# The first normalisation's moments on ScalarE in place of VectorE, in a gated cross-attention and expert kernel

### What does this kernel compute?

```python
# x (4, 1024, 256) f32, ctx (4, 64, 256), mask (4, 1024, 64); H = 256, 16 heads of 16, 8 experts of 1024
def _layernorm(x, axis=-1, eps=1e-05):
    m = jnp.mean(x, axis=axis, keepdims=True)
    v = jnp.var(x, axis=axis, keepdims=True)
    return (x - m) / jnp.sqrt(v + eps)

# cross-attention: queries from the rows, keys and values from the 64 rows of context
qh, kh, vh = split(q @ Wq.T + bq), split(k @ Wk.T + bk), split(v @ Wv.T + bv)
scores = where(mask == 0, -1e9, qh @ kh.T / sqrt(16))
attn = merge(softmax(scores) @ vh) @ Wo.T + bo

# experts: each row goes to the expert of its largest sigmoid
route = sigmoid(x @ Wr + br); max_prob = max(route); max_ind = argmax(route)
ffn = (gelu(x @ W1[e]) @ W2[e]) * max_prob      # e = max_ind of the row

x = x + tanh(g_xattn) * attn(_layernorm(x), ctx, ctx, mask)
x = x + tanh(g_ffn) * ffn(_layernorm(x))
```

### What does the change do?

VectorE's statistics and aggregation over each block's rows (4 of each a block) are gone, also from within the route. ScalarE instead makes four passes of four activations over a block: a copy whose accumulator output is the row's sum, the centring with the negated mean as bias, a square of the centred rows whose accumulator output is the sum of squares, and the scaling. The first two results go through GpSimd: the negated mean ahead of the centring, and epsilon and the power -0.5 ahead of the scaling. The order on ScalarE changes too: the sum of the next block stands at the end of a step (that of block 0 at the start of the first), the centring ahead of the first sums, the square ahead of the second exponentials, the scaling behind them. On GpSimd the scale stands behind the key masks. The next load of rows waits for the centring rather than for the scaling. Left out here: the names of semaphores and the calls of `route` in the closing steps, which lose their first argument.

```diff
@@ -230,8 +230,9 @@
         miT = [sb(f"miT{i}", [SK, BLK], i32, A) for i in range(2)]
         mb = [sb(f"mb{i}", [P, T, SK], bf16, A) for i in range(2)]
         mx = [sb(f"mx{i}", [SK + NH, BLK], f32r, A) for i in range(2)]
-        st = sb("st", [P, T, 6], f32, A)
-        mv = sb("mv", [P, T, 2], f32, A)
+        sx = sb("sx", [P, T], f32, A)
+        sq = sb("sq", [P, T], f32, A)
+        junk = sb("junk", [P, T, H], f32, A)
         ve = sb("ve", [P, T], f32, A)
         rs = sb("rs", [P, T], f32, A)
         nm = sb("nm", [P, T], f32, A)
@@ -403,7 +404,7 @@
 
                 def load_x(n):
 
-                    wait(sp, s["xn_ready"], T * (n.k - 1))
+                    wait(sp, s["x_centred"], T * (n.k - 1))
                     sp.dma_start(xt[n.h][:], x_v[n.k]).then_inc(x_in[n.h], 16)
 
                 def load_masks(n):
@@ -593,12 +594,17 @@
                     wait(pool, steps, b.k + 1)
                     pool.tensor_tensor(result, eps_out[:], half_exp[:], ALU.pow).then_inc(done_, 1)
 
-                def norm1_scales(n):
-                    wait(pool, s["stat_ready"], T * (n.k + 1))
+                def norm1_mean(n):
+                    pool.wait_ge(s["x_summed"], T * (n.k + 1))
                     wait(pool, s["x_centred"], T * n.k)
-                    pool.tensor_scalar(nm[:], mv[:, :, 0], -1.0, None, ALU.mult).then_inc(s["negated"], 1)
+                    pool.tensor_scalar(nm[:], sx[:], -1.0 / H, None, ALU.mult).then_inc(s["negated"], 1)
+
+                def norm1_scale(n):
+                    pool.wait_ge(s["x_squared"], T * (n.k + 1))
+                    pool.tensor_scalar(ve[:], sq[:], 1.0 / H, EPS, ALU.mult, ALU.add).then_inc(s["eps1"], 1)
                     wait(pool, s["xn_ready"], T * n.k)
-                    rstd(n, mv, ve, rs[:], s["stat_ready"], s["rstd_ready"], s["eps1"])
+                    pool.wait_ge(s["eps1"], n.k + 1)
+                    pool.tensor_tensor(rs[:], ve[:], half_exp[:], ALU.pow).then_inc(s["rstd_ready"], 1)
 
                 def keys(m):
 
@@ -665,11 +671,13 @@
                     if a is not None:
                         token_masks(a)
                     if n is not None:
-                        norm1_scales(n)
+                        norm1_mean(n)
                     if c is not None:
                         bias_rows(c)
                     if a is not None:
                         key_masks(a)
+                    if n is not None:
+                        norm1_scale(n)
                     if c is not None:
                         norm2_scale(c)
                     if b is not None and a is None:
@@ -745,16 +753,34 @@
                     act.wait_ge(s["wo_in"], 16 * 4)
                     act.activation(tgt[:], tg[:], ACT.Tanh).then_inc(s["setup_act"], 1)
 
-                def norm1(n):
+                def x_sum(n):
+                    act.wait_ge(x_in[n.h], 16 * (n.m + 1))
+                    wait(act, s["negated"], n.k)
+                    wait(act, s["x_squared"], T * n.k)
+                    for t in range(T):
+                        act.activation(junk[:, t, :], xt[n.h][:, t, :], ACT.Copy, accum_out=sx[:, t:t + 1])\
+                           .then_inc(s["x_summed"], 1)
+
+                def x_centre(n):
 
                     act.wait_ge(s["negated"], n.k + 1)
                     wait(act, s["xT_done"], HC * n.k)
                     for t in range(T):
                         act.activation(xn[:, t, :], xt[n.h][:, t, :], ACT.Identity, bias=nm[:, t:t + 1])\
                            .then_inc(s["x_centred"], 1)
+
+                def x_square(n):
+                    wait(act, s["eps1"], n.k)
+                    act.wait_ge(s["x_summed"], T * (n.k + 1))
+                    for t in range(T):
+                        act.wait_ge(s["x_centred"], T * n.k + t + 1)
+                        act.activation(junk[:, t, :], xn[:, t, :], ACT.Square, accum_out=sq[:, t:t + 1])\
+                           .then_inc(s["x_squared"], 1)
+
+                def x_scale(n):
                     act.wait_ge(s["rstd_ready"], n.k + 1)
                     for t in range(T):
-                        act.wait_ge(s["x_centred"], T * n.k + t + 1)
+                        act.wait_ge(s["x_squared"], T * n.k + t + 1)
                         act.activation(xn[:, t, :], xn[:, t, :], ACT.Copy, scale=rs[:, t:t + 1])\
                            .then_inc(s["xn_ready"], 1)
 
@@ -822,6 +848,8 @@
                     act.activation(warmed[:, n:n + 1], padding[:, 0:1], function)
 
                 def step(n, a, b, c, d):
+                    if n is not None and n.k == 0:
+                        x_sum(n)
                     if b is not None and b.h == 0:
                         place_values(b.m)
                     if b is not None:
@@ -830,14 +858,18 @@
                         q_hi(a)
                     if a is not None and a.k == 0:
                         gates()
+                    if n is not None:
+                        x_centre(n)
                     if b is not None:
                         sums(b, 0)
                     if d is not None:
                         route_exp(d)
                     if n is not None:
-                        norm1(n)
+                        x_square(n)
                     if b is not None:
                         exps(b, 1)
+                    if n is not None:
+                        x_scale(n)
                     if b is not None and b.k == LAST.k:
                         warm(ACT.Gelu, 0)
                     if c is not None:
@@ -852,6 +884,8 @@
                         maxima(a)
                     if n is not None:
                         xn_copy(n, 1)
+                    if n is not None and n.k + 1 < NBLK:
+                        x_sum(Blk(n.k + 1))
 
                 run_blocks(step)
 
@@ -1006,23 +1040,7 @@
                     su.add(dve.tensor_scalar(bo_b[:], bo_r, tgt[:, 0:1], None, ALU.mult))
                     su.end()
 
-                lnc = Chain(dve, s["stats1"], T)
                 ln2c = Chain(dve, s["stats2"], T)
-
-                def x_ready(n):
-                    dve.wait_ge(x_in[n.h], 16 * (n.m + 1))
-                    wait(dve, s["stat_ready"], T * n.k)
-                    lnc.begin(n.k)
-
-                def x_stats(n, t):
-                    lnc.add(dve.bn_stats(st[:, t, :], xt[n.h][:, t, :]))
-
-                def x_moments(n, t):
-                    if t == 0:
-                        wait(dve, lnc.sem, lnc.base + T)
-                        wait(dve, s["negated"], n.k)
-                        wait(dve, s["eps1"], n.k)
-                    dve.bn_aggr(mv[:, t, :], st[:, t, :]).then_inc(s["stat_ready"], 1)
 
                 def q_lo(a, c):
                     dve.wait_ge(s["q_hi"], HC * a.k + c + 1)
@@ -1077,15 +1095,7 @@
 
                 rch = Chain(dve, s["chain_route"], 8)
 
-                def route(n, c):
-
-
-                    def stats(t):
-                        if n is not None:
-                            x_stats(n, t)
-
-                    if n is not None:
-                        x_ready(n)
+                def route(c):
                     rch.begin(c.k)
                     dve.wait_ge(s["zT_done"], c.k + 1)
                     dve.wait_ge(s["rstd2_ready"], c.k + 1)
@@ -1094,18 +1104,14 @@
                         pay[c.k % NB][:, :, C_RSTD].unsqueeze(2).broadcast_to([P, T, E]), ALU.mult))
                     dve.tensor_tensor(z[:], z[:], br_b[:].unsqueeze(1).broadcast_to([P, T, E]), ALU.add)\
                        .then_inc(s["z_ready"], 1)
-                    stats(0)
                     dve.wait_ge(s["ez_ready"], c.k + 1)
                     rch.add(dve.tensor_scalar(e1[:], ez[:], 1.0, None, ALU.add))
                     rch.sync()
                     rch.add(dve.reciprocal(pr[:], e1[:]))
-                    stats(1)
                     rch.sync()
                     rch.add(dve.tensor_reduce(pm[:], pr[:], AX.X, ALU.max))
-                    stats(2)
                     rch.sync()
                     rch.add(dve.tensor_tensor(eq[:], pr[:], pm[:].unsqueeze(2).broadcast_to([P, T, E]), ALU.is_equal))
-                    stats(3)
                     rch.sync()
                     rch.add(dve.tensor_tensor(w_[:], eq[:], prio[:].unsqueeze(1).broadcast_to([P, T, E]), ALU.mult))
 
@@ -1117,9 +1123,6 @@
                     dve.tensor_tensor(onehot[:, 0:T, :], w_[:], wm[:].unsqueeze(2).broadcast_to([P, T, E]),
                                       ALU.is_equal).then_inc(s["onehot_ready"], 1)
                     rch.add(dve.tensor_scalar(tokid[:], tokid[:], float(BLK), None, ALU.add))
-                    if n is not None:
-                        for t in range(T):
-                            x_moments(n, t)
                     rch.sync()
                     rch.end()
 
@@ -1153,13 +1156,6 @@
                         for t in range(T):
```

(23 more changed lines are left out.)

### Where does the old version spend its time?

How to read it: one execution, slowest core, us unless ns; L and a number is a source line. 1 busy time by engine, 2 the same in 40 slices (tenths; PEclk the granted TensorE clock), 3 DMA queues, 4 the chain that set the end, 5 groups by cost and what they waited for, 6 DMA issues and landing times.

```text
span 477.4 us, 8678 instructions
## 1 busy us (share of the span) xinstructions
PE 436.5 (91%) x3054; PEld 343.8 (72%) x3054; DVE 377.5 (79%) x705; ACT 301.1 (63%) x471; POOL 205.5 (43%) x197
## 2 busy tenths in 40 slices
PE   4898999998989897979998999999999999999991
PEld 3444555454545453558898999999999999899991
DVE  3766979899999898896868769778878697788860
ACT  4456657565646543366467777777787777877850
POOL 7493325282828271462743432241443324424231
PEclk9999999999999999999999999999999999999996
DMA  6356030413112021593578666859839678497400
GB/s 190 119 161 217 3 110 1 112 45 112 56 56 91 0 91 54 152 337 103 177 241 300 210 220 198 284 176 332 274 125 318 213 218 301 146 350 233 124 14 11
DMA packets 56331, 77.26 MB, mean 162 GB/s; under 512 B 9162, under 2 KB 47179, under 8 KB 56288
## 3 DMA queue, kind: packets, MB, share of 16 engines
q1 hardware_dynamic: 52272, 65.51, 42.7%
q0 software_dynamic: 4016, 11.20, 6.7%
HBM read 65.50 MB, written 11.77 MB: 162 GB/s over the span
## 4 chain that ended last, share of the span: by engine, by line
PE 75%; DVE 14%; ACT 5%; issue 3%; DMA 1%; SPq 0%; POOL 0%; ACTq 0%; DVEq 0%; POOLq 0%
PE O L1761 14%; PE S L1726 8%; PE T L1726 8%; PE X L1424 6%; PE S L1535 6%; DVE smax L1039 5%; PE S L1739 4%; DVE w_l L1324 3%; PE S L1468 3%; PE O L1518 2%; ACT w_h L900 2%; PE O L1424 2%; PE O L1520 2%; PE T L1498 2%; DVE h_l L1346 2%
## 5 line engine op out<-in xcount | busy, mean ns | idle before, releaser
L728 POOL DMA_INDIRECT out<-o,o_idx x35 | 76.8, 2194 | 141.9 <-DVE o L1360 115.0
L1761 PE MATMUL O<-w_h,h_h 128*128 128x256 f32 x280 | 82.1, 293 | 1.8 <-DVE h_l L1346 1.8
L1761 PE MATMUL O<-w_l,h_h 128*128 128x256 f32 x280 | 79.2, 283 | 0.0
L1761 PE MATMUL O<-w_h,h_l 128*128 128x256 f32 x280 | 79.2, 283 | 0.0
L1329 DVE TENSOR_TENSOR w_l<-w_raw,w_h 128x2048 fp32r<-128x2048 f32 x21 | 48.1, 2290 | 9.5 <-ACT w_h L905 9.5
L1761 PEld LDWEIGHTS O<-w_h,h_h 128*128 128x128 f32 x280 | 53.6, 191 | 2.5 <-issue 2.0
L1049 DVE RECIPROCAL rden<-den 128x512 f32<-128x512 f32 x16 | 53.6, 3347 | 0.8
L1761 PEld LDWEIGHTS O<-w_l,h_h 128*128 128x128 f32 x280 | 53.6, 191 | 0.3
L1761 PEld LDWEIGHTS O<-w_h,h_l 128*128 128x128 f32 x280 | 53.5, 191 | 0.0
L1039 DVE TENSOR_REDUCE smax<-S 128x8 f32<-128x512 f32 x64 | 41.2, 686 | 11.6 <-PE S L1470 11.3
L1324 DVE TENSOR_TENSOR w_l<-w_raw,w_h 128x2048 fp32r<-128x2048 f32 (+1 forms) x22 | 48.1, 2188 | 0.5 <-ACT w_h L900 0.5
(11 more groups left out here) (259 smaller groups left out, 1154.4 us busy)
## 6 DMA issues: line engine op xcount, KB each, us to landing
w_raw<-W SPq DMA_DIRECT2D x46, 1024.0 KB, 6.9
g<-bins SPq DMA_DIRECT2D x16, 260.0 KB, 2.8
xt<-x SPq DMA_DIRECT2D x8, 512.0 KB, 3.7
pay<-x SPq DMA_DIRECT2D x8, 512.0 KB, 5.1
bins<-padding POOLq DMA_DIRECT2D x2, 1170.0 KB, 8.0
mi<-mask SPq DMA_DIRECT2D x8, 128.0 KB, 3.8
miT<-maskT SPq DMA_DIRECT2D x8, 128.0 KB, 4.7
g<-bins SPq DMA_DIRECT2D x7, 130.0 KB, 7.1
```

Source lines behind the costliest of these rows:

```text
L728: pool.indirect_dma_start(out=out_rows, out_offset=bass.IndirectOffsetOnAxis(ap=o_idx[b.h][:, t:t + 1], axis=0), in_=o_sb[b.h][:, t, :], i ...
L1761: mm = pe.matmul(O[t][:, 0:H], hh[b.h][:, f, z], ww[b.h][:, f, :], start=(f == 0 and n == 0), stop=(f == FC - 1 and n == 2))
```

### What were the times without the change?

| what | value |
|---|---|
| median of 3 runs | 483.16 us (481.23 to 486.01) |
| profiled execution, its own time | 479.17 us |
| its span | 477.4 us |
| PE busy | 436.5 us (91%) |
| DVE busy | 377.5 us (79%) |
| ACT busy | 301.1 us (63%) |
| POOL busy | 205.5 us (43%) |
| mean granted TensorE clock | 0.992 |

### Faster or slower?

Change in run time: +0.81%.

| what | before | after |
|---|---|---|
| median, 20 runs each | 481.94 us | 486.10 us |
| ratio, 95% interval | | 1.0081 (1.0050 to 1.0112) |
| profiled execution, its own time | 479.17 us | 483.75 us |
| its span | 477.4 us | 482.0 us |
| DVE busy | 377.5 us | 367.7 us |

A forecast was written before the change was run, and what follows sets the result against it. Steps of about 24 us were taken as mostly an unbroken TensorE run plus an unchanged tail; 1.6 + 0.5 + 1.5 - 0.5 = +3.1 us on 483.2 gave 486.3 us, 8 times in 10 between 483.0 and 490.0.

The forecast's parts named there:

- room for two more passes a step: Steady steps: ScalarE idles 1.57 us ahead of the next exponentials, so its two added passes of four activations cost nothing.
- VectorE's relief: Steady steps: 1.41 us of statistics leave VectorE; only TensorE's 0.48 us wait before first scores could return, credited 0.5 us in all.
- the turning: Start, block 0: TensorE turns the scaled rows from 14.98 us; with ScalarE's chain ending near 17 it moves by about 1.6 us.
- an accumulating pass: ScalarE's pass of four activations with the accumulator's output: estimated 2.0 us, against 1.70 us for the centring pass.
- the longer chain behind block 0's queries: Start, second block: the longer chain behind the queries' copy adds about 0.5 us.
- a late negated mean: GpSimd, waiting for the second block's squares, makes its next mean near 40 us; ScalarE's half of first exponentials comes 1.5 us late.
- The sum of 3.1 us: Whole kernel: 1.6 + 0.5 + 1.5 - 0.5 = +3.1 us, added to 483.2 us.

### Why was the prediction right, and where its steps were off?

**Main cause.** The change lost 3.9 us (2.4 to 5.4) because the first block's moments stand in an empty pipeline, where nothing hides them: copy, sum, negated mean, centring, square, reciprocal deviation and scaling pass back and forth between ScalarE and GpSimd until 16.49 us, where the rows were ready at 10.85 us before. With VectorE's moments restored for block 0 alone the kernel took 0.9994 of the time before (0.9960 to 1.0028), and the unaltered change 1.0101 on the same chip. That is 5 us for one of eight blocks. The second block loses 1.22 us more, and a steady step gives 0.59 back; with the second block's loss alone removed the kernel still took 1.0044. By the runs, 2.2 to 2.6 us of the loss are time at an equal clock; the rest goes with a lower granted clock.

**Steady steps: right.** I said that ScalarE has room for two more passes a step and that VectorE's relief returns 0.5 us in one step. ScalarE's busy time in such a step rose from 13.92 to 17.39 us, the other steps kept their length within 0.06 us, and the step with the wait before its first scores became 0.59 us shorter. With the first two blocks restored and blocks 2 to 7 changed, the kernel took 0.9975 of the time before. So 10 us less of busy time on VectorE bought 0.5 us: it was busy 92% of a step, yet the step ended by TensorE, and by the tail that the change left alone. The relief itself was smaller than the 1.41 us of statistics that I named, 1.22 us of busy time in that step.

**First block: the mechanism right, the size near.** I gave the turning 1.6 us of delay. Block 0's queries moved from 16.84 to 18.12 us, 1.28. But the changed start is fixed by ScalarE at 18.1 to 18.2 us in all four traces with that start, while the old one moves with TensorE's setup products: with both blocks restored it was 15.87. So the delay is 1.3 to 2.3 us, depending on those. My estimate of 2.0 us for an accumulating pass was too high; it costs no more than a plain one, 0.40 us an activation, with an accumulator read of 0.18 us that starts before the activation has ended.

**Second block: one term nothing, one too large, one road missing.** I had added 0.5 us for the longer chain behind block 0's queries; from the queries of block 0 to those of block 1 it is 14.61 us in both kernels, so the term is zero. I had then 1.5 us for ScalarE waiting, in order, for a late negated mean. That wait is in the trace: GpSimd makes the mean at 39.36 us (I had said near 40; it was 34.11 before), and ScalarE idles 1.67 us for it. But it costs only 0.48 us, by which the products of the values behind the late exponentials take longer, 2.41 instead of 1.93 us. The whole loss from block 1's queries to block 2's is 1.22 us, and the chain of waits of the changed kernel shows another road to the larger part:

```profile
25.88 0.20 POOL ve L604
...
26.22 1.04 POOL rs L607
27.26 0.73 POOL kp_h L614 x2
27.99 0.71 POOL kp_l L614 x2
...
28.82 0.78 POOL ti_i L641 x8
...
29.69 0.94 DVE th L1033
...
31.75 1.13 DVE wo L1039
32.88 1.06 DVE bo_b L1040
...
34.60 1.88 ACT p_f L810 x4
...
36.70 0.69 ACT q_h L796
```

GpSimd waits for block 1's squares and makes keys and constants late. VectorE's last setup, which waits for the constants, starts at 29.69 us, hardly other than before (29.91), though VectorE no longer makes moments ahead of it. It then runs beside GpSimd's making of the other keys and takes 4.24 us instead of 1.99. So it ends 1.20 us behind the start of block 1's queries instead of 0.45, and the first exponentials wait for it: 0.75 us. Moving only the reciprocal deviation behind the constants brought back 0.85 us, though the setup stayed at 4.35 us: about 0.3 us because the setup ended earlier, and the rest because ScalarE no longer waited for the negated mean. Moving the other keys away from the setup as well brought back the whole 1.22 us, and the scaling of one weight fell from 1.21 to 0.48 us. The Trainium skill, page "SBUF — State Buffer", section "Who interferes with whom", says that a VectorE operation in a two-port mode contends with GpSimd, that whoever issues first holds the shared ports for its whole instruction, and that the other is blocked until then. The trace agrees: 1.21 us beside GpSimd's multiplications and 0.48 without them. In which mode the scaling ran no trace shows.

**The clock: not in the prediction.** The sum of 3.1 us had no term for it. Kernels whose first block goes through ScalarE had median clocks of 0.980 and 0.981 (the change, two sets of runs), 0.982 (with GpSimd reordered) and 0.984 (only blocks 0 and 1 changed, four executions); kernels with block 0 restored had 0.985 and 0.987, the kernel before 0.986. Single executions overlap: the changed kernel's clocks go from 0.973 to 0.989, those of the kernel before from 0.976 to 0.992. In the traces, which are one execution each, ahead of the last microseconds the kernel before has no fall of the clock, both kernels with block 0 restored have one, between 188 and 200 us, and the four with a late first block have two, one between 192 and 204 us and another at 16 to 24, at 212 to 216 or at 256 to 260 us. In those four TensorE is busy 3.48, 3.11, 2.91 and 2.68 us of the 4 us from 12 to 16; the last two show a lower clock afterwards, 0.70 and 0.65 from 16 to 20 us, 0.87 and 0.50 from 20 to 24. The Trainium skill, page "TensorE: Matmul & The Clock Gate", section "What's actually happening", says that the gate sets the clock's ratio by how busy the array has been recently; the traces agree at the start, where the two falls follow the two least busy stretches, but with block 0 restored no fall followed 2.17 busy us of 4 at 252 to 256 us. What is shown is that the lower clock comes with the late first block in four sets of runs. That the idle time at the start is what lowers it is argued, not shown: the changed kernel's own trace has no fall at the start, but two later ones, at 196 and 256 us. They cost 2.5 us against the trace of the kernel before, which has the highest clock that this kernel showed, 0.992. Why the setup products end at 14.2 us in some executions and at 15.2 in others stays open too.

**Whole.** I forecast 486.3 us and +3.1; measured were 486.1 and, by the ratio, +3.9. The closeness is partly luck. My terms, 1.6 and 0.5 and 1.5 less 0.5, answer to 1.28, 0, 1.22 and 0.59 less, so about 1 us too much against the 2.06 us of delay at block 7, and the lower clock, which I had not thought of, stands on the other side. And I started from 483.2 us, the median of three runs, where 20 runs gave 481.9.

### What carries over to other kernels?

Price a change to a pipelined kernel twice: in the steady step, where idle time hides it, and at the start, where a chain of engines is bare; here giving the first of eight blocks back to VectorE took the whole loss away. Giving the first block another engine than the rest was worth 5 us. And when one engine waits longer, go through everything that stands behind it in its queue, since the cost may come out on a third engine that then runs beside a new neighbour.

### What did the runs show of the hardware?

- An activation of 128x256 f32 with the accumulator's output starts every 0.40 us, as one without; its ACTIVATION_READ_ACCUMULATOR of 0.18 us overlaps the activations and adds nothing.
- VectorE's casts and scalings between SBUF tiles took 2.5 to 4.3 times as long beside GpSimd's multiplications: a cast of 128x105 in 1.12 instead of 0.26 us, a scaling of 128x512 in 1.21 instead of 0.48 us. A product of 128x16 in the same stretch took 0.16 us, and 0.17 without them.
- One execution of the same program differs from the next by up to 6.7 us (478.99 to 485.68 for the kernel before on one chip), and the mean granted clock of each, 0.976 to 0.992, goes with nearly all of it.
- In the seven traces of ordinary length the clock fell between 188 and 204 us in all but that of the kernel before (0.50 to 0.92 in a stretch of 4 us), whether block 0 came late or not.
